# First loads of a four-layer fp32 kernel: x on a second DMA queue, whole weight units, odd unit first, 30 warming matmuls

**Profiler page.** The page is one execution under the profiler, slowest core; times in us unless marked ns, Lnnn a source line. Parts: engine busy times, 40 slices in busy tenths (PEclk is TensorE's granted clock), DMA queues, the critical chain, the costliest instruction groups (busy, mean ns, idle before and its releaser), DMA issues.

```text
span 245.5 us, 3473 instructions; the slowest of 8 cores (242.3 to 245.5 us)
## 1 busy us (share of the span) xinstructions
PE 232.6 (95%) x1348; PEld 204.0 (83%) x1348; DVE 162.2 (66%) x255; ACT 128.8 (52%) x213; POOL 19.2 (8%) x32
## 2 busy tenths in 40 slices
PE   6689899999999999999999999999999999999981
PEld 5367789888888888888888988888988888888971
DVE  2526899579866677657888656866856665565224
ACT  4435565368755567545777547755744433333010
POOL 8400110004420100000200000000000000000000
PEclk9999999999999999999999999999999999999996
DMA  6898586525997475453597553555544546500005
GB/s 142 183 287 282 215 246 213 214 100 193 301 309 273 131 271 183 172 171 142 180 256 268 183 175 121 190 175 176 188 180 171 174 171 224 203 4 0 0 0 171
DMA packets 8767, 44.42 MB, mean 181 GB/s; under 512 B 1104, under 2 KB 2016, under 8 KB 4528
## 3 DMA queue, kind: packets, MB, share of 16 engines
q1 hardware_dynamic: 7632, 40.37, 48.6%
q0 software_dynamic: 1120, 3.84, 5.9%
HBM read 43.16 MB, written 1.05 MB: 180 GB/s over the span
## 4 chain that ended last, share of the span: by engine, by line
PE 87%; DMA 6%; SPq 2%; DVE 2%; ACT 1%; issue 0%; DVEq 0%
PE acc L773 82%; DMA raw<-in_weights 6%; PE proj L773 4%; SPq L263 2%; DVE res L766 1%; SPq L259 1%; DVE b_first L543 1%; ACT whi L337 0%; DVE wlo L534 0%; ACT rows_hi L337 0%; DVEq L109 0%; DVE r L626 0%; DVE r_uv L626 0%; DVE rows_sum L622 0%
## 5 line engine op out<-in xcount | busy, mean ns | idle before, releaser
L773 PE MATMUL acc<-x_both,whi 128*128 128x512 f32 (+1 forms) x424 | 149.4, 394 | 4.4 <-DVE x_both L534 3.3
L773 PE MATMUL acc<-x_both,wlo 128*128 128x256 f32 x408 | 116.0, 284 | 0.0
L534 DVE TENSOR_TENSOR wlo<-raw,whi 128x1024 fp32r<-128x1024 f32 (+2 forms) x76 | 88.7, 1167 | 33.5 <-ACT whi L337 33.5
L773 PEld LDWEIGHTS acc<-x_both,whi 128*128 128x128 f32 x424 | 80.1, 192 | 21.4 <-issue 4.7
L337 ACT ACTIVATE whi<-raw 128x1024 fp32r<-128x1024 f32 (+2 forms) x76 | 76.5, 1007 | 22.8 <-PE acc L773 13.7
L773 PEld LDWEIGHTS acc<-x_both,wlo 128*128 128x128 f32 x408 | 79.0, 194 | 1.3
L773 PE MATMUL acc<-act_both,whi 128*128 128x512 f32 (+1 forms) x189 | 59.9, 373 | 0.0
L773 PE MATMUL acc<-act_both,wlo 128*128 128x256 f32 x168 | 47.2, 281 | 0.0
L773 PEld LDWEIGHTS acc<-act_both,whi 128*128 128x128 f32 x189 | 34.2, 189 | 6.4
L773 PEld LDWEIGHTS acc<-act_both,wlo 128*128 128x128 f32 x168 | 31.8, 189 | 0.1
L337 ACT ACTIVATE x_both<-res 128x256 fp32r<-128x256 f32 (+2 forms) x20 | 9.2, 461 | 34.9 <-DVE res L649 17.1
(11 more groups left out here) (109 smaller groups left out, 135.8 us busy)
## 6 DMA issues: line engine op xcount, KB each, us to landing
raw<-in_weights SPq DMA_DIRECT2D x33, 1024.0 KB, 5.1
raw<-in_weights SPq DMA_DIRECT2D x4, 512.0 KB, 12.1
out_y<-res SPq DMA_DIRECT2D x3, 256.0 KB, 2.9
raw<-in_weights SPq DMA_DIRECT2D x4, 128.0 KB, 4.9
res<-in_x SPq DMA_DIRECT2D x2, 256.0 KB, 4.5
raw<-in_weights SPq DMA_DIRECT2D x2, 256.0 KB, 9.7
raw<-in_last_weights SPq DMA_DIRECT2D x1, 512.0 KB, 3.2
res<-in_x SPq DMA_DIRECT2D x1, 384.0 KB, 6.6
```

The costliest lines, as they stand in the source:

```text
L534: return nc.vector.tensor_tensor(dst, src, hi.bitcast(F32), ALU.subtract)
L773: return pe.matmul(dst, stationary, moving, start=start, stop=stop)
```

**Timings so far.**

- median of 3 runs: 247.4 us (247.33 to 247.74)
- the profiled execution: 247.25 us
- its span, slowest core: 245.5 us (cores 242.3 to 245.5)
- PE busy: 232.6 us, 95%
- PE weight loads busy: 204.0 us, 83%
- DVE busy: 162.2 us, 66%
- ACT busy: 128.8 us, 52%
- POOL busy: 19.2 us, 8%
- DMA: 44.42 MB, mean 181 GB/s

**Computes.**

```python
x = x + (x @ W.T + b + (x @ A[id0].T) @ B[id0] * 2.0)            # layer 0: 1024 -> 1024, rank 16
g = x @ W_gate.T + 0.5 * (x @ A_gate[id1].T) @ B_gate[id1].T      # layer 1: 1024 -> 2752
u = x @ W_up.T   + 0.5 * (x @ A_up[id1].T)   @ B_up[id1].T
h = silu(g) * u
x = x + (h @ W_down.T + 0.5 * (h @ A_down[id1].T) @ B_down[id1].T)
x = x + (x @ B2[id2].T) @ A2[id2].T                               # layers 2 and 3: rank 16 alone
x = x + (x @ B3[id3].T) @ A3[id3].T
```

**Modification.** SP loads unit 1, then unit 0, each whole, then both units of every pair in one transfer without waiting for x. ACT issues x in two halves as its first instructions. Layer 0 takes unit 1 before unit 0, so ring places and the order of the output blocks follow L0_ORDER. x is split in five parts, units 1 and 0 in three and two. The gather of the agu factors waits for the split of unit 2. The projection of x and the adding of the low-rank terms move back by one unit (FIRST_ADD 3). WARM_UP goes from 14 to 30.

```diff
-EARLY = 3
...
-X_PARTS = [(0, 1), (1, 3), (3, 5), (5, 8)]
-W_PARTS = [(0, 0, 2), (0, 2, 4), (0, 4, 6), (0, 6, 8), (1, 0, 4), (1, 4, 8), (2, 0, 8), (3, 0, 8)]
+L0_ORDER = [1, 0, 2, 3, 4, 5, 6, 7]
+X_LOADS = [(0, 4), (4, 8)]
+X_PARTS = [(0, 1), (1, 2), (2, 4), (4, 6), (6, 8)]
+W_LOADS = [1, 0]
+W_PARTS = [(1, 0, 2), (1, 2, 4), (1, 4, 8), (0, 0, 4), (0, 4, 8), (2, 0, 8), (3, 0, 8)]
+FIRST_STEPS = [("w", 0), ("x", 1), ("w", 1), ("x", 2), ("x", 3), ("w", 2), ("x", 4), ("w", 3), ("w", 4), ("w", 5),
+               ("w", 6)]
...
-FIRST_ADD = 2
-WARM_UP = 14
+FIRST_ADD = 3
+WARM_UP = 30
...
-            def load_x(n):
-                k = slice(*X_PARTS[n])
-                sp.dma_start(res[:, k, :], x[:, k, :]).then_inc(x_in[n], 16)
-
-            for n, (u, a, b) in enumerate(W_PARTS):
-                c = slice(a * P, b * P)
-                sp.dma_start(raw_unit(u)[:, c], weights[u // 2][:, u % 2 * UNIT + a * P:u % 2 * UNIT + b * P]
+            for n, u in enumerate(W_LOADS):
+                sp.dma_start(raw_unit(u), weights[u // 2][:, u % 2 * UNIT:(u % 2 + 1) * UNIT]
                              ).then_inc(first_in[n], 16)
-                if n == 0:
-                    load_x(0)
-                if n + 1 < len(X_PARTS):
-                    load_x(n + 1)
-            sp.wait_ge(x_split, len(X_PARTS))
-            for u in range(2 * EARLY - 2, 2 * EARLY):
-                sp.dma_start(raw_unit(u), weights[u // 2][:, u % 2 * UNIT:(u % 2 + 1) * UNIT]
-                             ).then_inc(first_in[len(W_PARTS) + u % 2], 16)
-            for q in range(EARLY, N_LOADS):
+            for q in range(1, N_LOADS):
                 s = q % RAWS
                 if q >= RAWS:
-                    sp.wait_ge(split_done, split_count(2 * (q - RAWS) + 1))
+                    sp.wait_ge(split_done, max(split_count(2 * (q - RAWS)), split_count(2 * (q - RAWS) + 1)))
...
             gather(G_B0, b_raw[0:GRP], b0)
+            pool.wait_ge(split_done, split_count(2))
             gather(G_AGU, agu_raw[:], agu)
...
+            for n, (a, b) in enumerate(X_LOADS):
+                act.dma_start(res[:, a:b, :], x[:, a:b, :]).then_inc(x_in[n], 16)
             act.wait_ge(warm_set, 1)
             nc.scalar.activation(warm[:], warm[:], ACT.Silu)
...
-            for n in range(len(W_PARTS)):
-                first_hi(n)
-                if n == 0:
-                    first_x_hi(0)
-                if n + 1 < len(X_PARTS):
-                    first_x_hi(n + 1)
-                if W_PARTS[n][0] == 2:
-                    a0_hi()
+            first_x_hi(0)
+            for what, n in FIRST_STEPS:
+                if what == "x":
+                    first_x_hi(n)
+                else:
+                    first_hi(n)
+            a0_hi()
             b0_hi()
...
-            for m in range(KH):
+            for m, u in enumerate(L0_ORDER):
...
-                if m == 1:
+                if m == FIRST_ADD - 1:
                     pe.wait_ge(factor_done, F_A0)
...
-                    for late in range(FIRST_ADD):
+                    for late in range(m):
                         add_b0(late)
```

More of the change, by code:

```diff
@@ L49, with split_to @@
 F_BGU = [4, 6, 7, 9]
-X_PARTS = [(0, 1), (1, 3), (3, 5), (5, 8)]
-W_PARTS = [(0, 0, 2), (0, 2, 4), (0, 4, 6), (0, 6, 8), (1, 0, 4), (1, 4, 8), (2, 0, 8), (3, 0, 8)]
+L0_ORDER = [1, 0, 2, 3, 4, 5, 6, 7]
[5 more added lines that the diff above has]
+               ("w", 6)]
 OUT_PARTS = [(0, 1), (1, 2), (2, 4), (4, 6), (6, 8)]
-assert W_PARTS[-1][0] + 1 <= RING
+W_FIRST = max(u for u, _, _ in W_PARTS)
+assert W_FIRST + 1 <= RING and sorted(L0_ORDER) == list(range(KH))
 T_0, T_GU, T_D, T_UV = range(1, 5)
 def split_count(u):
-    if u <= W_PARTS[-1][0]:
-        return sum(w <= u for w, _, _ in W_PARTS)
-    return len(W_PARTS) + u - W_PARTS[-1][0]
+    if u <= W_FIRST:
+        return max(n + 1 for n, (w, _, _) in enumerate(W_PARTS) if L0_ORDER.index(w) <= L0_ORDER.index(u))
+    return len(W_PARTS) + u - W_FIRST
+def split_to(u, k):
+    return 1 + next(n for n, (w, a, b) in enumerate(W_PARTS) if w == u and a <= k < b)
 def part_of(parts, k):
@@ L73, in ring_index @@
 def ring_index(u):
+    if u < KH:
+        return L0_ORDER.index(u)
     return u if u < U_DT else u - 1
@@ L176, in adapted_layers @@
         bias_mask_in = sem("bias_mask_in")
-        x_in = [sem(f"x_in{k}") for k in range(len(X_PARTS))]
-        first_in = [sem(f"first_in{n}") for n in range(len(W_PARTS) + 2)]
+        x_in = [sem(f"x_in{k}") for k in range(len(X_LOADS))]
+        first_in = [sem(f"first_in{n}") for n in range(len(W_LOADS))]
         raw_in = [sem(f"raw_in{s}") for s in range(RAWS)]
@@ L400, in _, with raw_landed @@
                        11: lambda: bgu_hi(3), 12: bd_hi, 13: ur_hi, 16: uv_hi, 17: s23_hi}
+            def raw_landed(u):
+                s, q = (u // 2) % RAWS, u // 2
+                if q == 0:
+                    act.wait_ge(first_in[W_LOADS.index(u)], 16)
+                else:
+                    act.wait_ge(raw_in[s], 16 * (q // RAWS + (s > 0)))
             def unit_hi(u):
@@ L404, in unit_hi @@
                     return
[L405 to L409, removed]
+                raw_landed(u)
                 if u == U_DT:
@@ L421, in first_hi @@
                 c = slice(a * P, b * P)
-                act.wait_ge(first_in[n], 16)
-                rounded(whi[:, u, c], raw_unit(u)[:, c]).then_inc(hi_done, 1)
+                raw_landed(u)
+                rounded(whi[:, ring_index(u), c], raw_unit(u)[:, c]).then_inc(hi_done, 1)
             def round_rows(t, n, rows=slice(0, P)):
@@ L433, in round_rows, with x1_round @@
                 rounded(rows_hi[rows], t[rows]).then_inc(t_rounded, 1)
-            def x1_round(m):
-                act.wait_ge(x1_done, m + 1)
+            def x1_round(n):
+                m = L0_ORDER[n]
+                act.wait_ge(x1_done, n + 1)
                 rounded(x1hi[:, m, :], res[:, m, :]).then_inc(x1_hi, 1)
@@ L480, in first_x_hi @@
                 k = slice(*X_PARTS[n])
-                act.wait_ge(x_in[n], 16)
+                act.wait_ge(x_in[part_of(X_LOADS, X_PARTS[n][0])], 16)
                 rounded(xhi[:, k, :], res[:, k, :]).then_inc(x_hi, 1)
-            for n in range(len(W_PARTS)):
-                first_hi(n)
-                if n == 0:
-                    first_x_hi(0)
-                if n + 1 < len(X_PARTS):
-                    first_x_hi(n + 1)
-                if W_PARTS[n][0] == 2:
-                    a0_hi()
+            first_x_hi(0)
+            for what, n in FIRST_STEPS:
+                if what == "x":
+                    first_x_hi(n)
+                else:
+                    first_hi(n)
+            a0_hi()
             b0_hi()
@@ L615, in first_lo @@
                 c = slice(a * P, b * P)
+                r = ring_index(u)
                 dve.wait_ge(hi_done, n + 1)
-                low(wlo[:, u, c], raw_unit(u)[:, c], whi[:, u, c]).then_inc(split_done, 1)
+                low(wlo[:, r, c], raw_unit(u)[:, c], whi[:, r, c]).then_inc(split_done, 1)
             def sum_rows(t, n, rows=slice(0, P)):
@@ L627, in rows_of, with x1, x1_low @@
                                                       t[rows], ALU.mult, ALU.add)
[L629 to L632, removed]
+            def x1(n):
+                m, sums = L0_ORDER[n], acc[n % 4]
+                dve.wait_ge(group_done, n + 1)
+                done = x1_part if n in WIDE else x1_done
+                nc.vector.scalar_tensor_tensor(res[:, m, :], sums[:, 0:TB], bias_sb[:, m:m + 1], res[:, m, :],
                                                ALU.add, ALU.add).then_inc(done, 1)
-                if m in WIDE:
-                    dve.wait_ge(x1_part, m + 1)
-                    nc.vector.tensor_tensor(res[:, m, :], acc[m % 4][:, TB:2 * TB], res[:, m, :], ALU.add
+                if n in WIDE:
+                    dve.wait_ge(x1_part, n + 1)
+                    nc.vector.tensor_tensor(res[:, m, :], sums[:, TB:2 * TB], res[:, m, :], ALU.add
                                             ).then_inc(x1_done, 1)
-            def x1_low(m):
-                dve.wait_ge(x1_hi, m + 1)
+            def x1_low(n):
+                m = L0_ORDER[n]
+                dve.wait_ge(x1_hi, n + 1)
                 low(x1lo[:, m, :], res[:, m, :], x1hi[:, m, :]).then_inc(x1_split, 1)
@@ L702, in find_rows @@
                 nc.vector.tensor_tensor(bgu_rows[:], bgu_rows[:], bgu_rule[:, 1, :], ALU.add).then_inc(rows_known, 1)
[L704 to L707, removed]
+            first_x_lo(0)
+            for what, n in FIRST_STEPS:
+                if what == "x":
+                    first_x_lo(n)
+                else:
+                    first_lo(n)
+                if (what, n) == ("w", 1):
                     find_rows()
[L709 to L712, removed]
+            a0_lo()
             dve.wait_ge(bias_mask_in, 16)
@@ L801, in tile, with add_b0 @@
                 return slice(m * P, (m + 1) * P)
```

(24 more changed lines are left out.)

**Predicted.** The prediction took PE to bound the kernel from 26.14 us on. Unit 4 starting about 2.9 us earlier, less 0.3 for DVE, gave 247.4 - 2.6 = 244.8 us, range 243.4 to 247.0.

**After the run.** Change in run time: +2.2%.

The changed kernel takes 253.16 us (median of 4 runs, 253.03 to 253.52) where the kernel before took 247.51 us beside it (247.33 to 247.74). The ratio is 1.0218, 95% interval 1.0194 to 1.0242: 5.65 us slower, not the 2.6 us faster that was forecast. The profiled execution took 253.03 us; its slowest core is core 0 with a span of 251.2 us, the others lie at 247.3 to 250.9. The profile before showed core 6.

A forecast was written before the change was run, and what follows sets the result against it.

The forecast's parts named there:

- PE to be the limit from the adding on: From 26.14 us on PE runs without a break through the rest of layer 0; passing that point earlier shortens the whole.
- both halves of x and units 1 and 0 on the chip by about 9 us, and units 2 and 3 by about 14: Start of layer 0: larger transfers and a second queue land these loads then; transfers ended at 17.88 and 21.18 us before.
- The second queue: First loads: with larger transfers it was to bring x and units 1 and 0 by about 9 us; no separate size.
- The longer warming: Start of PE: it was to help units 1 and 0 be done by the time unit 2 is ready, near 16.3 us.
- the adding to come at 24.1: Layer 0: unit 2 ends near 19.2, projection 2.0, unit 3 2.9, so low-rank terms are added near 24.1 us, not 26.14.
- four units done at the adding as worth 2.9 us: Layer 0, at the adding of the low-rank terms: four units are done and not three, worth 2.9 us.
- 2.5 us from the adding until unit 4 starts: After the adding: DVE splits unit 4 only after the first output block, a new wait; unit 4 starts near 26.6 us.
- The rival that the forecast named as the strongest: Start: units 2 and 3 land only at 17.9 us, adding near 27.9, unit 4 at 30.4, time 248.3; no own chance.

**Why the prediction was wrong.**

The main cause of the measured 1.0218 is in two pieces. The larger is the adding of the low-rank terms moved back by a unit: with FIRST_ADD back at 2 alone the ratio was 1.0095, so it costs 1.2 points, 2 to 3 us, of which 1.91 us are a wait that every core shows and that is gone without it. The other is unit 1 loaded ahead of unit 0: with that order undone too the ratio was 1.0029, another 0.7 points, about 1.6 us. What is left, 0.3 points (0.06 to 0.52 by the interval), is the price of whole units, early loads and longer warming together, where the forecast had a gain. The order was undone only beside FIRST_ADD, and its price in the change as it stands is worked out, not run. The runs with FIRST_ADD at 2 and either order were made on different chips, each against the kernel before on the same chip; a run on the second chip with unit 1 first, FIRST_ADD at 2 and 14 warming matmuls gave 1.0123, so the order shows there as well.

- The forecast took PE to be the limit from the adding on, so that whatever starts unit 4 earlier or later shifts the end by as much. Right: unit 4 started 6.0 us later on the slowest core (35.45 against 29.48 us), and the span grew by 5.7.
- It put both halves of x and units 1 and 0 on the chip by about 9 us, and units 2 and 3 by about 14, because the transfers were larger and on two queues. This step failed. ACT could start to round the first half of x only at 9.48 to 11.26 us and the second at 12.83 to 16.62 us. I did not ask which unit came first. With unit 1 first and FIRST_ADD at 2 the eight cores took in 91 to 135 GB/s from 5 to 8 us (111 to 157 in the change as it stands); with unit 0 first, sizes and queues the same, 191 to 223, and the first real matmul moved from 9.57 to 12.32 us down to 7.6 to 9.3. Large transfers as such were not slow: with unit 0 first they brought 305 to 367 GB/s from 3 to 5 us, where the kernel before took in 65 to 166. But the kernel before had its first real matmul at 4.62 to 5.92 us all the same, since its first step needs only 128 KB of each operand.
- The second queue was to help. It does nothing measurable: the kernel before with x on ACT's queue came to 0.9988 (0.9965 to 1.0011), and the change with all first loads on one queue, FIRST_ADD at 2, to 1.0085 against 1.0095.
- The longer warming was to help units 1 and 0. It did not in this order. On core 0 thirty matmuls end at 7.79 us, PE then idles 4.05 us, and the 512-column matmuls run at 0.63 us until about 24 us, 0.40 after it; the granted clock is 0.50 from 12 to 24 us and 0.96 from 24 to 28, that is 1.2 GHz and, but for the first of it, 2.4. The Trainium skill, "TensorE: Matmul & The Clock Gate", section "What's actually happening", says that the throttled clock is the default and that activity releases it. The trace agrees: the matmuls got faster at 24 us, after PE had worked without a break from 18.63. And the warming came too early: on core 7 its thirty matmuls took 5.10 us, not 6.42, so they had become faster before they ended, and after an idle of 4.5 us the granted clock was 0.50 from 12 to 16 us. With 14 of them, FIRST_ADD at 2, the ratio was 1.0123 (1.0093 to 1.0153) against 1.0095 (1.0063 to 1.0127): no clear difference.
- Units 1 and 0 were to be done on PE by 16.3 us and the adding to come at 24.1. This failed with the steps above. PE got to the fifth block of its first unit at 18.63 us on core 0 and ran that block and the next seven at half clock; the two units were done at 25.5 us and the adding came at 32.92, 8.8 us later than forecast (27.7 to 32.9 on the eight cores).
- The forecast counted four units done at the adding as worth 2.9 us, against 2.5 us from the adding until unit 4 starts. The distance was right (32.92 to 35.45). But the 2.9 us are work that is moved, and not work saved, as PE has the same sum to do up to unit 4. What the move does by itself is to take away unit 3, behind which DVE had split unit 4 before. That lays the 1.91 us bare, and it can win only where PE would have waited at the adding (0.74 us on the slowest core before). The forecast put the pair down as a gain of 0.4 us (0.8 with the 0.44 us of the adding itself, which lie inside the 2.5), where the run without the move was 1.2 points faster. With the late landings this turned the sign.
- Missing altogether: the 1.9 us idle can let TensorE's clock fall. On core 7 the granted clock was 0.50 from 32 to 34 us, and unit 4 took 4.41 us, where it took 2.86 on a core without the fall.
- The rival that the forecast named as the strongest had units 2 and 3 come only at 17.9 us, since whole units share the bandwidth with what is queued behind them. The sharing was real, but it fell on x and decided little: with units 2 to 5 held back until x had landed, the second half of x was rounded from 11.6 to 13.6 us on, units 2 and 3 came later (20.55 us on core 0), and the ratio was 1.0187 (1.0140 to 1.0233), not told apart from the change.

What stays open is why the odd unit first is slow. Each row of a pair of units holds unit 0 in its first 4 KB and unit 1 in its second, in memory and in the raw buffer alike; no run told the side that is read from the side that is written. With the first loads cut into small pieces, unit 1 still first, cores took in 32 to 66 GB/s from 3 to 5 us and the ratio was 1.0299. That this is the same effect is not shown: there the issuing of five transfers alone took ACT 2.9 to 7.1 us, and the first real matmul came late (11.0 to 11.5 us) just on the cores where it took 5.7 us or more.

**What to carry to other kernels.**

When a stage is moved against an engine that serves it, ask what that engine did behind the work that is moved away: here DVE's splitting was hidden behind one unit of matmuls, and moving that unit ahead laid 1.9 us bare, with a fall of the clock behind it on five of eight cores. Count moved work as moved, not as gained. In a start bound by loads, the first step should need few bytes, and the rate of the first microseconds has to be measured for each order, since here it differed by a factor of 1.4 to 2.5 from 5 to 8 us at equal sizes and, on core 0, equally busy DMA engines.

**What the runs showed of the hardware that was not expected.**

- Starting with the second half of each 8 KB row and not with the first took the rate from 5 to 8 us from 191-223 to 91-135 GB/s, with a DMA share of 0.91 on core 0 both times.
- With the first loads in five pieces on each of two queues, issuing five of them took ACT 2.9 to 7.1 us; two 512 KB halves took it 0.89 us, and the four pieces of x, with the kernel before changed to issue them from ACT, 1.85.
- An idle of 1.91 us on PE was followed by half clock on cores 1, 2, 3, 5 and 7 of the changed kernel (four or five 512-column matmuls of 0.63 us each), starting about 0.8 us after work had resumed on core 7, and by none on cores 0, 4 and 6.
- The granted clock is not always a witness for a low clock: in the kernel before, core 6 has matmuls of 0.63 us from 15.12 to 18.32 us, and its windows give a granted clock of 1.00 from 14 to 18 us. Durations show what the clock column misses.
